# Attention of a four-layer kernel: input rows as stationary operand of the second product, value matrix applied to each block's result, 12 blocks of 264 queries

**Profile.** The page is one execution under the profiler, slowest core; times in us unless marked ns, Lnnn a source line. Parts: engine busy times, 40 slices in busy tenths (PEclk is TensorE's granted clock), DMA queues, the critical chain, the costliest instruction groups (busy, mean ns, idle before and its releaser), DMA issues. The chain is left out here.

```text
span 1722.5 us, 54330 instructions; the slowest of 8 cores (1709.7 to 1722.5 us)
## 1 busy us (share of the span) xinstructions
PE 1563.9 (91%) x23121; PEld 1399.4 (81%) x23121; DVE 1106.4 (64%) x1976; ACT 1038.5 (60%) x2794; POOL 1011.8 (59%) x720
## 2 busy tenths in 40 slices
PE   5988999999999996889999999999999795888886
PEld 4986787777877875788999999999999784666665
DVE  1457999999999994345555555555554245766664
ACT  1985676776767763335666666666665454676754
POOL 2767999999999994014555555555555300666650
PEclk8999999999999998899999999999999896999997
DMA  6431010010100101410000000000001310000001
GB/s 151 131 94 45 18 30 27 24 30 21 30 24 27 30 21 31 151 46 7 20 20 20 19 20 20 20 8 13 15 14 53 109 34 10 22 18 21 16 11 25
DMA packets 72386, 62.18 MB, mean 36 GB/s; under 512 B 12816, under 2 KB 70096, under 8 KB 72144
## 3 DMA queue, kind: packets, MB, share of 16 engines
q1 hardware_dynamic: 70128, 55.49, 11.4%
q10 hardware_dynamic: 2016, 3.21, 0.5%
HBM read 47.01 MB, written 11.66 MB: 34 GB/s over the span
## 5 line engine op out<-in xcount | busy, mean ns | idle before, releaser
L748 POOL TENSOR_TENSOR tri_work<-tri_v,tri_work 128x1024 f32<-128x1024 f32 (+1 forms) x294 | 571.6, 1975 | 212.7 <-ACT tri_psum L577 112.4
L646 DVE TENSOR_TENSOR tri_work<-tri_v,tri_psum 128x1024 f32<-128x1024 f32 (+1 forms) x490 | 491.3, 1036 | 77.9 <-PE tri_psum L423 74.6
L1761 POOL TENSOR_TENSOR global_p_low<-global_ring,global_p_high 128x512 fp32r<-128x512 f32 (+1 forms) x208 | 255.2, 1227 | 269.0 <-ACT global_ring L1644 269.0
L423 PE MATMUL tri_psum<-tri_work,tri_v_diag 128*32 128x128 f32 (+1 forms) x12544 | 366.1, 259 | 48.6 <-DVE tri_work L646 20.2
L423 PEld LDWEIGHTS tri_psum<-tri_work,tri_v_diag 128*32 128x32 f32 x12544 | 279.5, 110 | 126.6 <-DVE tri_work L646 50.8
L1724 DVE TENSOR_TENSOR global_top<-global_psum,global_top 128x512 f32<-128x512 f32 (+1 forms) x195 | 128.8, 661 | 242.1 <-PE global_psum L1585 240.9
L1648 ACT ACTIVATE global_ring<-global_psum 128x512 f32<-128x512 f32 (+1 forms) x208 | 119.4, 574 | 236.2 <-DVE global_top L1724 199.3
L1585 PE MATMUL global_psum<-global_q_high,global_k_high 128*128 128x256 f32 (+1 forms) x832 | 235.4, 283 | 4.3 <-DVE global_q_low L1660 4.3
L1585 PE MATMUL global_psum<-global_q_low,global_k_high 128*128 128x256 f32 (+1 forms) x832 | 233.1, 280 | 0.0
L1585 PE MATMUL global_psum<-global_q_high,global_k_low 128*128 128x256 f32 (+1 forms) x832 | 232.9, 280 | 0.0
L1599 PE MATMUL global_psum<-global_v_parts,global_p_high 128*128 128x258 f32 (+1 forms) x800 | 229.1, 286 | 2.6 <-POOL global_p_low L1761 2.6
(11 more groups left out here) (243 smaller groups left out, 2871.1 us busy)
## 6 DMA issues: line engine op xcount, KB each, us to landing
global_x_first<-in_xq_cols SPq DMA_DIRECT2D x16, 256.0 KB, 2.8
tri_wo<-in_xk_rows SPq DMA_DIRECT2D x16, 256.0 KB, 3.4
tri_w<-in_xk_cols SPq DMA_DIRECT2D x16, 256.0 KB, 4.1
tri_work<-in_xq_rows SPq DMA_DIRECT2D x32, 128.0 KB, 2.6
tri_work<-in_xq SPq DMA_DIRECT2D x64, 64.0 KB
global_projections<-x_centred SPq DMA_DIRECT2D x6, 512.0 KB, 5.2
qT<-global_projections ACTq DMA_DIRECT2D x12, 256.0 KB, 3.1
global_qT<-qT SPq DMA_DIRECT2D x12, 256.0 KB, 2.8
```

The lines of the kernel that those rows point to most:

```text
L423: mm = nc.tensor.matmul(to.rearrange("p (e j) -> p e j", e=2)[:, :, 0:W], v1_diag[:, block * 32:block * 32 + 32], two[:, a, g], start=(u = ...
L646: nc.vector.tensor_tensor(prod_d[k % 2][:, 0:CU * W].rearrange("p (d j) -> p d j", d=CU), v2[:, c:c + CU, :], psum[:, A[n % 2], (c // D) * ...
L748: nc.gpsimd.tensor_tensor(prod_p[k % 2][:, 0:CU * W].rearrange("p (d j) -> p d j", d=CU), v2[:, c:c + CU, :], a_sb[n % 2][:, h * N:h * N + ...
L1761: nc.gpsimd.tensor_tensor(low, slot(e), high.bitcast(F32), ALU.subtract).then_inc(s["p_low"], 1)
```

**Old kernel.**

| what | value |
|---|---|
| time, median of 3 runs | 1827.07 us (1724.71, 1827.07, 1842.59) |
| span of the profiled execution, slowest core (core 4) | 1722.5 us, beside the nearest timed run of 1724.71 us |
| spans of the eight cores | 1709.7 to 1722.5 us |
| mean granted TensorE clock | 0.957 to 0.963 |
| TensorE busy | 1563.9 us, 91% |
| VectorE busy | 1106.4 us, 64% |
| ScalarE busy | 1038.5 us, 60% |
| GpSimd busy | 1011.8 us, 59% |

**Computes.**

```python
xn = (x - mean) * rsqrt(var + LN_EPS) * ln_gamma + ln_beta
xf = xn.reshape(B, H * W, C)
q = xf @ w_q + b_q;  k = xf @ w_k + b_k;  v = xf @ w_v + b_v
scores = einsum('bnc,bmc->bnm', q, k) * scale
attn = softmax(scores, axis=-1)
out = einsum('bnm,bmc->bnc', attn, v)
return xn + (out @ w_p + b_p).reshape(B, H, W, units)
```

**Change tried.** The value projection leaves the opening stage. The main loop multiplies the probabilities with the input rows themselves: a 128 x 128 piece of the rows (high or low part) is the stationary operand, the probabilities of one key tile and 264 queries move, and the result lies transposed, channels by queries, in two PSUM banks. After a block it is split in two parts (ScalarE and VectorE) and multiplied with the folded value matrix in three tiles of 88 queries, 18 products a block, of which 6 wait until the first tile's bank is free. One channel of the rows is replaced by ones for the sum of the probabilities, and the fold subtracts its column from the value matrix to make up for it. The low part of the input rows is formed by GpSimd in the opening stage, and both parts of the queries go to DRAM, so that VectorE has no queries to split later. There are 12 blocks of 264 queries; a step is one key tile, values follow 40 steps after scores, and the shift is copied from PSUM to SBUF once a block. Weights for the third layer are loaded into the space of the keys. Cut to its core:

```diff
 QUERIES = HEAD_TOK + TAIL * REACH
-QB = 2 * P
-BLOCKS = -(-QUERIES // QB)
...
+BLOCKS = 12
+QTILES = 3
+QT = 88
+QB = QTILES * QT
+assert (BLOCKS - 1) * QB < QUERIES <= BLOCKS * QB
...
                 dve.wait_ge(wT_mm, bank + 1)
                 nc.vector.tensor_tensor(to, psum[:, bank, :].rearrange("p (m c) -> p m c", m=KC),
                                         gamma[:, :].unsqueeze(1).to_broadcast([P, KC, E]), ALU.mult).then_inc(wT_copy, 1)
+
+            dve.wait_ge(wT_copy, 3)
+            for m in range(KC):
+                nc.vector.tensor_scalar(wvD[:, m, :], wvT[:, m, :], wvT[:, m, E - 1:E], None, ALU.subtract).then_inc(wT_copy, 1)
+            nc.vector.memset(wv_high[:, 0, E:VH].bitcast(F32), 0.0)
...
+            def _(pool):
+                def body(g, ahead, now, queries):
+                    if now:
+                        tiles = slice(g * T4, (g + 1) * T4)
+                        pool.wait_ge(s["v_high"], after(g))
+                        nc.gpsimd.tensor_tensor(v_low[:, tiles, 0:E - 1], x_in[g % X_SLOTS][:, :, 0:E - 1],
+                                                v_high[:, tiles, 0:E - 1].bitcast(F32), ALU.subtract).then_inc(s["v_low"], 1)
...
+                    if queries:
+                        columns = query_columns(g)
+                        if g >= 2:
+                            dve.wait_ge(q_stored[g % 2], slot_after(g - 2, 2))
+                        for k in range(KC):
+                            dve.wait_ge(s["q_high"], after(g, KC, k + 1))
+                            nc.vector.scalar_tensor_tensor(q_out[g % 2][1][:, k, 0:columns], psum[:, 2 + k, 0:columns], bqk[:, k:k + 1],
+                                                           q_out[g % 2][0][:, k, 0:columns].bitcast(F32), ALU.add, ALU.subtract
+                                                           ).then_inc(s["q_low"], 1)
...
-                    if now:
+                    if queries:
                         pe.wait_ge(s["k_high"], after(g))
                         pe.wait_ge(s["k_low"], after(g))
-                        wait_past(pe, s["v_low"], after(g - 1))
-                        for t in range(T4):
-                            tile = slice(g * BANK + t * P, g * BANK + (t + 1) * P)
-                            for k in range(KC):
-                                for at_, (k_part, w_part) in enumerate(((k_high, wv_high), (k_low, wv_high), (k_high, wv_low))):
-                                    mm = nc.tensor.matmul(psum[:, 6 + t // 2, (t % 2) * E:(t % 2 + 1) * E],
-                                                          k_part[:, k, tile], w_part[:, k, :],
-                                                          start=(k == 0 and at_ == 0), stop=(k == KC - 1 and at_ == 2))
-                        mm.then_inc(s["v_mm"], 1)
-                    if queries:
-                        wait_past(pe, s["q_copy"], after(g - 1, KC))
+                        wait_past(pe, s["q_low"], after(g - 1, KC))
...
                     if now:
-                        act.wait_ge(s["v_mm"], after(g))
-                        nc.scalar.activation(v_high[:, g * T4:(g + 1) * T4, :], psum[:, 6:8, :].rearrange("p a (t c) -> p (a t) c", c=E),
-                                             ACT.Copy).then_inc(s["v_high"], 1)
+                        act.wait_ge(x_loaded[g % X_SLOTS], (g // X_SLOTS + 1) * 16)
+                        nc.scalar.activation(v_high[:, g * T4:(g + 1) * T4, 0:E - 1], x_in[g % X_SLOTS][:, :, 0:E - 1], ACT.Copy
+                                             ).then_inc(s["v_high"], 1)
...
-        STEPS = BLOCKS * PAIRS
...
+        STEPS = BLOCKS * KT
...
-            for t in range(STEPS + LAG + 1):
+            for t in range(STEPS + LAG + 6):
                 body(t, t if t < STEPS else None, t - LAG if 0 <= t - LAG < STEPS else None)
...
                 def scores(t):
...
+                    n, kt = divmod(t, KT)
...
                     wait_past(pe, s["scores_copy"], after(t - SBANKS))
-                    for half in range(2):
...
+                    q_high, q_low = q_parts[n % 2]
+                    keys = slice(kt * P, kt * P + P)
+                    for k in range(KC):
+                        for at_, (k_part, q_part) in enumerate(((k_high, q_high), (k_high, q_low), (k_low, q_high))):
+                            mm = nc.tensor.matmul(s_psum(t), k_part[:, k, keys], q_part[:, k, :],
+                                                  start=(k == 0 and at_ == 0), stop=(k == KC - 1 and at_ == 2))
                     mm.then_inc(s["scores_mm"], 1)
...
+                    m, kt = divmod(v, KT)
...
                     pe.wait_ge(s["p_low"], after(v))
-                    p_high, p_low = parts(v)
...
-                        kt = 2 * pair + half
-                        for a, size in query_tiles(m):
-                            of = slice(a * P, a * P + size)
...
+                    p_high, p_low = p_slots[v % PARTS]
+                    for c in range(KC):
+                        of = slice(c * P, c * P + P)
+                        for at_, (v_part, p_part) in enumerate(((v_high, p_high), (v_low, p_high), (v_high, p_low))):
+                            mm = nc.tensor.matmul(o_psum(m)[:, c], v_part[:, kt, of], p_part,
+                                                  start=(kt == at_ == 0), stop=(kt == KT - 1 and at_ == 2))
                     mm.then_inc(s["pv_mm"], 1)
 
+                def project_values(m, tiles):
+                    if tiles[0] == 0:
+                        pe.wait_ge(s["y_low"], after(m))
+                    else:
+                        pe.wait_ge(s["y_ready"], QTILES * m + tiles[0] - 1)
+                    for a in tiles:
+                        of = slice(a * QT, a * QT + QT)
+                        for k in range(KC):
+                            for at_, (y_part, w_part, columns) in enumerate(((y_high, wv_high, VH), (y_low, wv_high, VH), (y_high, wv_low, E))):
+                                mm = nc.tensor.matmul(projected(m, a)[:, 0:columns], y_part[:, k, of], w_part[:, k, 0:columns],
+                                                      start=(k == at_ == 0), stop=(k == KC - 1 and at_ == 2), skip_group_check=True)
+                        mm.then_inc(s["out_mm"], 1)
...
                 def turn_maxima(n):
-                    wait_past(pe, s["shifted"], after(n - 1, PAIRS))
-                    pe.wait_ge(s["joined"], after(n))
-                    for a, size in query_tiles(n):
-                        mm = nc.tensor.transpose(maxT(n)[:, a * P:(a + 1) * P], joined[:, a * P:a * P + size], eye)
...
+                    pe.wait_ge(s["tile_max"], after(n, KT))
+                    for a in range(QTILES):
+                        mm = nc.tensor.transpose(maxT[:, a * P:(a + 1) * P], tops[n % 2][:, a * QT:a * QT + QT], eye)
                     mm.then_inc(s["maxT_mm"], 1)
...
                 def body(t, now, value):
                     if value is not None:
                         values(value)
...
-                    n = block_end(t, 1)
+                    n = block_end(t, 2)
                     if n is not None:
                         turn_maxima(n)
-                    n = block_end(t, 2)
+                    n = block_end(t, 4)
                     if n is not None:
                         spread_shift(n)
                     if now is not None:
                         scores(now)
-
...
+                    m = block_end(t, LAG + 2)
+                    if m is not None:
+                        project_values(m, (0, 1))
+                    m = block_end(t, LAG + 4)
+                    if m is not None:
+                        project_values(m, (2,))
...
-                    e = pair_ahead(t, 2)
+                    e = tile_ahead(t, 2)
...
+                    m = block_end(t, LAG + 1)
+                    if m is not None:
+                        act.wait_ge(s["pv_mm"], after(m, KT))
+                        wait_past(act, s["out_mm"], tiles_done(m - 1))
+                        nc.scalar.activation(y_high, o_psum(m), ACT.Copy).then_inc(s["y_high"], 1)
...
+                def copy_shift(n):
+                    dve.wait_ge(s["shift_mm"], after(n))
+                    wait_past(dve, s["shifted"], after(n - 1, KT))
+                    nc.vector.tensor_copy(shift, shift_psum).then_inc(s["shift_copy"], 1)
...
+                def split_values(m):
+                    dve.wait_ge(s["y_high"], after(m))
+                    nc.vector.tensor_tensor(y_low, o_psum(m), y_high.bitcast(F32), ALU.subtract).then_inc(s["y_low"], 1)
...
+                def finish(m, tiles):
+                    dve.wait_ge(s["out_mm"], QTILES * m + tiles[-1] + 1)
+                    for a in tiles:
...
                 def add_shift(d):
-                    if d is not None:
-                        m = d // PAIRS
-                        dve.wait_ge(s["shift_mm"], after(m))
...
```

(81 more changed lines are left out.)

336 lines of the change are left out of this document (127 added, 209 removed).

**Estimate beforehand.** TensorE was taken to set the pace, with the chain's slack deciding: 1723 - 8 (products) + 5 (opening not gained) + 43 (residual bursts) + 17 (shift) + 10 (end) = 1790 us, range 1708 to 1840.

**After the run.** New time over old: 1.050, so slower.

| | before | after |
|---|---|---|
| runs that the ratio rests on, us | 1724.71 (with later kernels 1725.60 to 1729.66) | 1812.59, 1812.81, 1836.39 |
| ratio of the two | | 1.050, 95% interval 1.035 to 1.065 |
| span of the profiled execution, slowest core | 1722.5 | 1810.8 |
| median span of the 8 cores | 1715.6 | 1807.5 |

The medians over all runs, 1814.01 and 1824.6 us, lie closer together only because most runs of before fell in a state in which one die runs at a lower clock; the ratio leaves such runs out. The change makes the kernel 5% slower, by about 88 to 92 us.

The account below looks back on a forecast made before the run.

Parts of the forecast that it names:

- the opening stage: Before the main loop: value projection leaves, 192 products, -23 us, taken as -18 because loads and evictions share the stage.
- the end: Last 40 steps, only values products, bound by ScalarE; last block's evictions and projection stand alone: +10 us.
- The residual bursts: Main loop: GpSimd's three operations in a row delay the next subtraction; TensorE waits 1.3 us three times in 11 blocks: +43.
- The slack: Main loop: chain from last score product through GpSimd's subtraction takes 2.7 us against 2.9 for two steps, slack 0.2.
- The shift computation: VectorE, once a block: comes 2 us late, 1.15 us of it one tiny operation: +17 us.
- Products in the loop: TensorE: wider products +11 us, narrow thirteenth block gone -27, value projection back behind each block +26.
- its deduction of 5 us: Opening stage: 5 us added to the sum as the part of the opening's gain not obtained.
- the lateness might be absorbed: Main loop: extra projection products and real op times leave 1 us more slack; 1715 us, chance of faster 0.12.

Follow-up runs that it names:

- the kernel without waits: The changed kernel with residual operations in three successive steps, subtraction one step further ahead and last additions paced; 1747.46 to 1752.65 us, 1.013 times before.

**Why the prediction was right in its main step and wrong in others.**

The main cause of the 5%: TensorE waits for GpSimd's low part of the probabilities. It waited 66.8 us in the main loop against 5.9 before, 61 of the 92 us by which the median span grew; products cost 24 more, and what follows the loop 7. The change halved the step (one key tile, 1.46 us, instead of two, 2.84). The work between the scores of a step and the values products that stand behind it in TensorE's order (maximum, copy, exponentials, subtraction) still had to fit in two steps, which are now half as long. That left a slack of 0.26 us where there had been 1.57. Work that comes in bursts and does not shrink with the step, three residual operations of 2.2 to 2.7 us on GpSimd three times a block and the shift computation on VectorE once a block, no longer fits. With the residual operations spread over three steps, the subtraction moved one step ahead and VectorE's last additions paced, all at once, the waits fell to 9.5 us and the kernel from 1812.6 to about 1751 us (1.013 times before).

The prediction started from a base of 1723 us, so that its 1790 us stood for 67 us slower; measured were 88 to 92. Beside the median of 1827.07 us given for the kernel before, 1790 us would read as a gain, and there was none. The steps that failed are the opening stage, priced by TensorE's products alone; the end, priced by ScalarE; and the short gaps and the lower clock that come with waits, which the sum put at nothing. Point by point:

- The residual bursts, 1.3 us three times a block, +43 us: 41.0 us on the profiled core. The mechanism is right. With the burst alone spread over three steps, no wait over 0.4 us was left there, and the loop was 42.6 us shorter; that is near by chance, as 6 us of it are waits behind the last scores and some 15 us of short gaps work against it. The three bursts of a block cost 1.9, 0.6 and 1.2 us each and not 1.3, and one takes up to 2.7 us and not 2.2, because VectorE's additions run beside it. What that stretching cost in the kernel after was not measured by itself.
- The slack, 0.2 us: 0.26. It came out by luck in part. The five durations that the prediction lists add up to 2.3 us, but it used 2.7; the trace has 2.5 us from the start of the maximum to the end of the subtraction.
- The shift computation, +17 us: 8.9 us. The mechanism is right, the size was twice too large. The operation of 1.15 us by which it was priced needs 0.16 us; the rest was waiting behind a GpSimd operation, and at one key tile a step the operations it can wait behind are shorter (0.76 us instead of 1.29).
- Products in the loop, +10 us (11 for the width, 26 for the projection, less 27 for the narrow block): 12.5 in the kernel without waits, so near by two errors that cancel. A product of 264 columns came every 122 ns, 4 ns more than before, so that 4,608 of them make 18 us and not 11; and the narrow block's products of 64 columns came every 106 ns in the mean, not 80, so that leaving it out gave 32 us and not 27. With the 26 of the projection that makes 12.
- Short gaps and the clock, not in the sum: products cost 24.4 us after the change itself, 12 more than in the kernel without waits. About half of that is products at half clock (1.2 GHz), granted for 27 us of the loop after, 9 before and 8 without waits; the rest is gaps of under 0.4 us. Both went with the waits.
- The opening stage, a gain of 13 us: 1 us by the first score product, 1 to 5 us by the length of the stage. This step failed. It priced the stage by TensorE's products, 192 fewer at 118 ns. The change also stores both parts of the queries, twice the bytes, and from 710 to 745 us the DMA queues were busy 9 tenths and more but for one dip. With all but 16 columns a group of the low part not stored, 4 to 8 us came back. The rest of the loss stays open: half clock was granted for 30 us of the stage instead of 18, and the splits were not tested. The prediction also took its deduction of 5 us twice, once in the 18 us for 23 and once in the sum.
- The end, +10 us for values products alone on the path and the last block's projection: about 19. 12 are new waits behind the last scores (14.0 against 1.8) and 7 come behind the last values product, of which the projection and its evictions are 5. This step failed too: the prediction had the end bound by ScalarE. It missed that the shift was now read from SBUF, so that VectorE's addition has two inputs there; a run of 24 of them shut GpSimd out for 8.2 us. Pacing them alone took 9.0 us from the loop.
- That the lateness might be absorbed by the projection's extra products, at 1715 us: did not happen. The projection stands at other key tiles than the residual work.

The opening's gain that did not come (12 us), the products (14) and the end (9) are 35 us more than forecast. The waits in the part of the loop with scores are 49 us more than before (53.0 against 4.1) where 60 were forecast, 11 less. Together they make 24 us, the difference between the 67 us forecast and the 91 to 92 of the median spans. So part of the forecast's nearness is errors of opposite sign.

The addition that was stretched to 0.94 us when a subtraction ran (0.42 alone) looked like the cause in the profile after, with 260 us busy. By itself it is not: in the kernel with all three edits TensorE was busy 99.91 of 100 us, and the additions were stretched more often. The Trainium skill, SBUF — State Buffer, "Who interferes with whom", says that a VectorE instruction with two SBUF inputs contends with a GpSimd instruction that reads SBUF. By that rule, the traces agree: before, with the shift in PSUM, the addition of 512 columns took 677 ns in the median with a GpSimd operation under way at its start and 681 ns without.

**What to carry to other kernels.**

When a step is made shorter, write down for each engine what it does in a step and what comes in bursts, and compare the burst, less the engine's idle time in a step, with the slack of the chain. When a step is halved, double the number of steps that lie between a result and its use, or cut the bursts. A busy share of 60% on the other engines says nothing of this: GpSimd was busy 59% before and 61% after. And price a stage by each of its resources again when a change takes work from one of them: here the products left and the bytes doubled.

**What the runs showed of the hardware that was not expected.**

- An addition on VectorE with both inputs in SBUF took 0.42 us while GpSimd was idle and 0.93 us (median) when a GpSimd operation was under way at its start; with one input in PSUM (before) there was no such difference: 512 columns took 681 ns without a GpSimd operation and 677 with one. GpSimd's residual operations too rose from 0.74 to 0.93 us beside such additions.
- Tiny VectorE operations on SBUF were long for the same reason. Durations (min/median/max) of the two additions of 2 columns in the shift computation before, and of the two of 3 columns after:

```profile
L1678 DVE TENSOR_TENSOR global_with_bias<-global_row_max,global_xn_dot x13: 160/161/1116, 778.8 to 1331.4; 128x2 f32<-128x2 f32 x12, 64x1 f32<-64x1 f32 x1
```

```profile
L1680 DVE TENSOR_TENSOR global_neg_max<-global_xn_dot,global_with_bias x13: 163/1237/1242, 779.0 to 1332.5; 128x2 f32<-128x2 f32 x12, 64x1 f32<-64x1 f32 x1
```

```profile
L1670 DVE TENSOR_TENSOR global_with_bias<-global_row_max,global_xn_dot x12: 158/750/767, 776.9 to 1383.6; 88x3 f32<-88x3 f32 x12
```

```profile
L1672 DVE TENSOR_TENSOR global_neg_max<-global_xn_dot,global_with_bias x12: 157/158/605, 777.1 to 1383.8; 88x3 f32<-88x3 f32 x12
```

  160 ns when free; 1.24 us beside subtractions of 1.29 us before, 0.75 us beside those of 0.76 us after. The long one ends 0.01 to 0.02 us after the subtraction that it ran beside. The wait falls on whichever of the two comes when GpSimd has just begun.
- In an unbroken run of 24 such additions VectorE either kept GpSimd out to the end or took turns with it. In the changed kernel one subtraction lasted 8.2 us, until the additions were over, on eight cores of eight. With the residual operations spread the same run did so on three cores; on the other five additions and subtractions alternated, and the run took 17.3 us instead of 8.3. With a wait for GpSimd's progress put between the additions the longest subtraction was 1.05 us.
- In stretches without waits a product of the loop came every 122.2 ns with 264 columns against 118.3 with 256 to 258: some 3% more columns cost 3.3% more time. Products of 64 columns came every 106 ns in the mean.
